# A fused attention and expert layer: the order of the router's and the stores' work is changed

**Profile.** How to read it: one execution, slowest core, us unless ns; L and a number is a source line. 1 busy time by engine, 2 the same in 40 slices (tenths; PEclk the granted TensorE clock), 3 DMA queues, 4 the chain that set the end, 5 groups by cost and what they waited for, 6 DMA issues and landing times.

```text
span 2010.2 us, 51416 instructions
## 1 busy us (share of the span) xinstructions
PE 1941.3 (97%) x17288; PEld 1681.1 (84%) x17288; DVE 1749.8 (87%) x4112; ACT 1612.1 (80%) x5095; POOL 1382.6 (69%) x2023
## 2 busy tenths in 40 slices
PE   5999999999999999999999999999999999999996
PEld 4888888888888888888888888888888888888885
DVE  6899888898898988888888989889888898898875
ACT  4887888888788887888878888787887888788775
POOL 7877766577756867657775686666767568665753
PEclk8999999999999999999999999999999999999999
DMA  5110211112311132221222122211222212221344
GB/s 206 59 54 20 69 59 52 60 46 78 93 61 49 46 93 80 64 60 39 84 85 70 59 66 73 80 49 62 72 69 75 64 54 64 72 88 49 101 131 150
DMA packets 84562, 145.99 MB, mean 73 GB/s; under 512 B 9808, under 2 KB 63184, under 8 KB 84176
## 3 DMA queue, kind: packets, MB, share of 16 engines
q1 hardware_dynamic: 78160, 125.93, 19.8%
q0 software_dynamic: 6144, 16.79, 2.6%
HBM read 102.05 MB, written 40.63 MB: 71 GB/s over the span
## 4 chain that ended last, share of the span: by engine, by line
PE 75%; DVE 12%; issue 6%; POOL 6%; ACT 1%; DMA 0%; POOLq 0%; DVEq 0%
PE ps_g L807 32%; PE ps_g L940 11%; PE ps_g L929 11%; PE ps_s L888 9%; PE ps_g L869 4%; DVE neg_max L1126 2%; PE ps_g L888 2%; DVE prob L1138 2%; PE ps_s L883 2%; POOL qk_rot L544 2%; POOL rms_inv L550 1%; PE ps_g L883 1%; DVE qk_cos L1110 1%; DVE qk_sin L1110 1%; POOL qk_rot L555 1%
## 5 line engine op out<-in xcount | busy, mean ns | idle before, releaser
L544 POOL TENSOR_TENSOR qk_rot<-qk_cos,qk_sin 128x128 f32<-128x128 f32 x1024 | 444.2, 464 | 514.3 <-PE ps_g L869 509.2
L807 PE MATMUL ps_g<-w_qkv,xn_t 128*128 128x384 f32 (+1 forms) x3072 | 638.1, 351 | 8.0 <-DVE w_qkv L1240 4.8
L807 PEld LDWEIGHTS ps_g<-w_qkv,xn_t 128*128 128x128 f32 x3072 | 524.1, 189 | 32.2 <-issue 22.6
L550 POOL TENSOR_TENSOR rms_inv<-ss,neg_half 128x8 f32<-128x8 f32 x256 | 422.8, 1652 | 0.0
L673 ACT ACTIVATE prob<-ps_s,neg_max 128x512 f32<-128x512 f32 (+2 forms) x768 | 417.5, 567 | 0.1
L681 ACT ACTIVATE prob_t<-ps_g 128x512 f32<-128x512 f32 (+2 forms) x768 | 395.8, 533 | 19.1 <-PE ps_g L929 14.8
L929 PE MATMUL ps_g<-ident,prob 128*128 128x128 f32 x2560 | 372.6, 275 | 19.0 <-DVE prob L1138 9.5
L929 PEld LDWEIGHTS ps_g<-ident,prob 128*128 128x128 f32 x2560 | 297.7, 141 | 46.7 <-DVE prob L1138 18.8
L555 POOL TENSOR_TENSOR qk_rot<-qk_rot,rms_inv 128x256 f32<-128x256 f32 x512 | 317.6, 641 | 20.1
L940 PE MATMUL ps_g<-prob_t,v 128*64 128x512 f32 (+3 forms) x2048 | 305.5, 440 | 3.3 <-ACT prob_t L681 2.3
L1126 DVE TENSOR_REDUCE neg_max<-ps_s 128x2 f32<-128x1024 f32 (+2 forms) x384 | 308.4, 859 | 0.0
(11 more groups left out here) (117 smaller groups left out, 3057.7 us busy)
## 6 DMA issues: line engine op xcount, KB each, us to landing
w_tile<-w_dram SPq DMA_DIRECT2D x120, 512.0 KB, 3.5
x_rows_s<-x_dram SPq DMA_DIRECT2D x120, 128.0 KB, 2.1
y_dram<-y_rows_s SPq DMA_DIRECT2D x120, 128.0 KB, 1.7
xin<-in_x SPq DMA_DIRECT2D x16, 512.0 KB, 4.1
out<-acc SPq DMA_DIRECT2D x15, 512.0 KB, 5.0
w_dram<-w_tile SPq DMA_DIRECT2D x8, 512.0 KB, 2.9
x_dram<-xn SPq DMA_DIRECT2D x2, 1920.0 KB, 17.8
y_back<-in_expert_t SPq DMA_DIRECT2D x8, 256.0 KB, 4.5
```

The costliest lines, as they stand in the source:

```text
L544: r = pool.tensor_tensor(rot[:, :, a, :], cos[:, :, a, :], sin[:, :, 1 - a, :], ALU.add)
L550: pool.tensor_tensor(rms_inv[:, ts[0]:ts[-1] + 1, :], ss[:, ts[0]:ts[-1] + 1, :], neg_half[:, :, :], ALU.pow).then_inc(s_pool_self, 1)
L807: r = pe.matmul(ps, lhs(a, c), rhs(b, c), start=(c == parts[0] and (a, b) == TERMS[0]), stop=(c == parts[-1] and (a, b) == TERMS[-1]))
```

**Timings so far.**

| What | Value |
|---|---|
| Time, median of 3 runs | 2012.45 us (2009.82 to 2012.68) |
| Profiled execution | 2012.0 us, span 2010.2 us |
| Granted TensorE clock, mean | 0.992 |
| TensorE matmuls, busy | 1941.3 us, 97% of the span |
| VectorE, busy | 1749.8 us, 87% |
| ScalarE, busy | 1612.1 us, 80% |
| GpSimd, busy | 1382.6 us, 69% |
| Chain that ended last | PE 75%, DVE 12%, issue 6%, POOL 6%, ACT 1% |

**Task.**

```python
xn = _layernorm(x)
x = x + _L0_attn_ref(xn, wqkv, wo, q_norm_w, k_norm_w) + _L0_ffn_ref(xn, gate_w, expert_w)

# attention: q, k, v of 16 heads; rmsnorm and rope on q and k
attn = jnp.einsum('bhtd,bhsd->bhts', q, k) * scale
attn = softmax(jnp.where(causal, attn, -jnp.inf))
out  = jnp.einsum('bhts,bhsd->bhtd', attn, v)   # then the output projection

# experts
scores = jnp.einsum('bsh,eh->bse', x, gate_w)
chosen = jnp.argmax(scores, axis=-1)
onehot = jax.nn.one_hot(chosen, 8)
y = x + jnp.einsum('bsef,bse->bsf', jnp.einsum('bsh,efh->bsef', x, expert_w), onehot)
```

**Patch.** Five things are moved or rewritten. SyncE's queue stores a tile of expert results in the unit after that of its gather of rows (the place at which ScalarE writes it), so the store of a batch's output no longer stands behind it. The choice of an expert is made by two reductions and three whole-tensor operations in place of a search per tile of rows, all in one place of one unit, and for batch 0 in unit 1 in place of unit 0. The expert rows are added in two halves, in two units. The ranks of a group are made one unit sooner, and the slot search is spread over three units. GpSimd's extra work (`row_deviations`, `split_weights`, `start_rows`) comes behind a wait for VectorE's first scaling of the probabilities in the unit, and behind the scatters and gathers.

```diff
         def ranks_in(u):
-            if u == U - PAIRS - 1:
-                return G - 1
-            return batch_of(u) // GROUP if live(u) and u % (GROUP * PAIRS) == PAIRS and u < U - PAIRS else None
+            return batch_of(u) // GROUP if live(u) and u % (GROUP * PAIRS) == PAIRS - 1 else None
         def slots_in(u):
-            return G - 1 if u == U - PAIRS else ranks_in(u - 1) if u < U - PAIRS else None
+            if u >= U - PAIRS:
+                return ranks_in(u - 1)
+            return ranks_in(u - 2)
...
         # SyncE, unit(u)
-                for i in sorted_tiles(u):
+                for i in tiles_before(u) + tiles_now(u):
                     store(i)
                     if i + DEPTH < G * NS:
                         fetch(i + DEPTH)
-                b = added_in(u)
-                if b is not None:
-                    for n, rows in enumerate(row_parts(b)):
-                        sp.wait_ge(s_y_added, b + 1 + n)
+                if added_in(u) and 1 in added_in(u)[1]:
+                    b = added_in(u)[0]
+                    for rows in row_parts(b):
+                        sp.wait_ge(s_y_added, 2 * b + rows.stop // 2)
                         sp.dma_start(out_rows[b][:, rows, :], acc[:, b % 4, rows, :]).then_inc(s_out_stored[b % 2], 16)
...
         # GpSimd, unit(u)
+                if scatters(u):
+                    scatter_rows(*scatters(u))
+                for b, ts in gathers(u):
+                    gather_rows(b, ts)
+                if live(u):
+                    pool.wait_ge(s_scaled_prob[1], u + 1)
                 if live(u) and pair_of(u) == STATS_PAIR and batch_of(u) + 1 < B:
                     row_deviations(batch_of(u) + 1)
                 if 0 <= u < E:
                     split_weights(u)
                 if live(u) and pair_of(u) in (0, START_PAIR):
                     start_rows(batch_of(u), pair_of(u))
-                if scatters(u):
-                    scatter_rows(*scatters(u))
-                for b, ts in gathers(u):
-                    gather_rows(b, ts)
...
-            def find_top(b):
-                dve.wait_ge(s_gate, NT * (b + 1))
-                for t in range(NT):
-                    r = dve.max(top[:, t, :], scores_g[:, t, :])
-                own(r)
-                for t in range(NT):
-                    r = dve.max_index(top_i[:, t, :], top[:, t, :], scores_g[:, t, :])
-                own(r)
-            def mark_chosen(b):
-                own(dve.tensor_copy(chosen[:, :], top_i[:, :, 0]))
-                at = b % GROUP * NT
-                for t in range(NT):
-                    r = dve.tensor_scalar(onehot[:, at + t, :], tile_no[:, 0:E], chosen[:, t:t + 1], None, ALU.is_equal)
-                own(r)
+            def choose(b):
+                dve.wait_ge(s_gate, NT * (b + 1))
+                own(dve.tensor_reduce(top[:, :], scores_g[:, :, :], AX.X, ALU.max))
+                own(dve.tensor_tensor(is_top[:, :, :], scores_g[:, :, :], top[:, :].unsqueeze(2).to_broadcast([P, NT, E]),
+                                      ALU.is_equal))
+                own(dve.tensor_tensor(is_top[:, :, :], is_top[:, :, :], below[:, :].unsqueeze(1).to_broadcast([P, NT, E]),
+                                      ALU.mult))
+                own(dve.tensor_reduce(chosen[:, :], is_top[:, :, :], AX.X, ALU.min))
+                at = b % GROUP * NT
+                own(dve.tensor_tensor(onehot[:, at:at + NT, :], below[:, :].unsqueeze(1).to_broadcast([P, NT, E]),
+                                      chosen[:, :].unsqueeze(2).to_broadcast([P, NT, E]), ALU.is_equal))
                 dve.tensor_copy(onehot_b[:, at * E:(at + NT) * E], onehot[:, at:at + NT, :].rearrange("p t e -> p (t e)"))\
                     .then_inc(s_onehot, 1)
...
-            def add_experts(b, rows):
-                dve.wait_ge(*back_sem(b))
-                dve.wait_ge(s_proj_added, PAIRS * b + (PAIRS if rows.stop == NT else PAIRS - 1))
+            def add_experts(b, half):
+                rows = slice(half * NT // 2, (half + 1) * NT // 2)
+                dve.wait_ge(*back_sem(b, half))
+                dve.wait_ge(s_proj_added, PAIRS * b + PAIRS - 1 + half)
...
         # VectorE, unit(u)
                     if pair_of(u) == CHOOSE_PAIR:
-                        find_top(b)
-                        if b == B - 1:
-                            mark_chosen(b)
-                if u == 0:
-                    find_top(0)
-                if live(u) and pair_of(u) == 0 and (u == 0 or batch_of(u) < B - 1):
-                    mark_chosen(batch_of(u))
+                        choose(b)
+                if u == 1:
+                    choose(0)
...
-                elif slots_in(u) is not None:
+                elif slots_in(u) is not None and slots_in(u) < G - 1:
                     find_slots(slots_in(u))
+                if ranks_in(u - 1) is not None and ranks_in(u - 1) < G - 1:
+                    find_first(ranks_in(u - 1))
+                if slots_in(u - 1) is not None and slots_in(u - 1) < G - 1:
+                    find_tiles(slots_in(u - 1))
                 if live(u):
                     scale_probs(u, 0)
...
                     take_rank(u)
-                    if ranks_in(u) < G - 1:
-                        find_first(ranks_in(u))
-                if slots_in(u) is not None and slots_in(u) < G - 1:
-                    find_tiles(slots_in(u))
```

More of the change, by code:

```diff
@@ L102, in block_program @@
         ln_rstd = sb("ln_rstd", [P, NT])
-        top = sb("top", [P, NT, 8])
-        top_i = sb("top_i", [P, NT, 8], U32)
+        top = sb("top", [P, NT])
+        is_top = sb("is_top", [P, NT, E])
+        below = sb("below", [P, E])
         chosen = sb("chosen", [P, NT])
@@ L283, in added_in @@
                 g, half = divmod(b, GROUP)
-                if u == (U + 1 + half if g == G - 1 else min(U, g * GROUP * PAIRS + (31 if g < G - 2 else 30) + 3 * half)):
-                    return b
+                last = U + 1 + half if g == G - 1 else min(U, g * GROUP * PAIRS + (31 if g < G - 2 else 30) + 3 * half)
+                if u == last:
+                    return b, (0, 1) if last >= U else (1,)
+                if u == last - 1 and last < U:
+                    return b, (0,)
             return None
@@ L398, in gathered, with back_sem @@
             return xn[:, b % GROUP, :, :] if b >= B - GROUP else y_back[:, :, :]
-        def back_sem(b):
-            return (s_y_last[b % GROUP], 16 * NT) if b >= B - GROUP else (s_y_back[b % 2], NT * loads(b))
+        def back_sem(b, half):
+            return (s_y_last[b % GROUP], 16 * NT) if b >= B - GROUP else (s_y_back[half], 8 * NT * (b + 1))
         def loads(i, of=2):
@@ L570, in gather_rows @@
                 if 1 <= b < B - GROUP:
-                    pool.wait_ge(s_y_added, b)
+                    pool.wait_ge(s_y_added, 2 * b)
                 for t in ts:
@@ L574, in gather_rows @@
                     pool.indirect_dma_start(gathered(b)[:, t, :], None, y_dram[g % 2],
-                                            bass.IndirectOffsetOnAxis(ap=at, axis=0)).then_inc(back_sem(b)[0], 16)
+                                            bass.IndirectOffsetOnAxis(ap=at, axis=0)).then_inc(back_sem(b, t // 2)[0], 16)
             def split_weights(n):
@@ L1218, in unit @@
                     take_rank(u)
-                    if ranks_in(u) < G - 1:
-                        find_first(ranks_in(u))
-                if slots_in(u) is not None and slots_in(u) < G - 1:
-                    find_tiles(slots_in(u))
[L1223 to L1226, removed]
+                if added_in(u):
+                    b, halves = added_in(u)
+                    for half in halves:
+                        add_experts(b, half)
                 if live(u):
@@ L1250, in _ @@
             dve.wait_ge(s_iota_dve, 1)
+            own(dve.tensor_scalar(below[:, :], tile_no[:, 0:E], float(-E), None, ALU.add))
             own(dve.tensor_scalar(thresholds[:, :], tile_no[:, 0:GT], float(P), None, ALU.mult))
```

**Effect.** The edit saved 1.8% of the run time.

The changed kernel takes 1976.03 us (median of 4 runs, 1975.56 to 1977.43) against 2012.57 us of the kernel before in the same series: 36.5 us less, a ratio of 0.9821 with a 95% interval of 0.9804 to 0.9838. The forecast was 1996 us, 16.5 us less, with a range of 1990 to 2003 us, so the direction held and the size was more than twice the forecast.

A forecast was written before the change was run, and what follows sets the result against it. TensorE was taken to bound the kernel, matmuls busy 97% of the span. Savings of 11.2, about 3 and 3 us made 17 us, with 1 us at most for added work and 1 us for reappearing gaps: 1996 us, range 1990 to 2003.

The forecast's parts named there:

- The chain from the store to TensorE: Six batch starts: late output store holds GpSimd 5.20 us, TensorE loses 2.26 us; queuing it a unit sooner takes 11.2 us off.
- The units that mark the experts: Six units delay VectorE's sorted rows 0.4 us each, the last group's search 2.0 us; about 3 us off.
- VectorE's spare time: In the expert choice VectorE sheds much work, but most of that was claimed to be slack; no size given.
- The slot search and the halves: Slot search in three units and the added halves: put 1 us at most into units with room.
- Unit 0: VectorE turns to ScalarE's row sums only after the choice, TensorE waits 8.12 us; choice in unit 1 takes 3 us off.
- The fear that GpSimd's wait would make rotations late: GpSimd's 1.39 us sum in 32 units, if wholly before needed rotations: 44 us outweigh the 17, time near 2040 us.

**Why the prediction had the sign right and the size wrong.**

**The main cause.** The largest part of the gain is GpSimd's new place for its extra work. That part alone brought the kernel before from 2011.94 to 1988.39 us, 23.5 us; the changed kernel without it took 1991.22 us, 15.2 of the 36.5 us more. The two numbers differ because the earlier store cures some of the same units. The new place does two things. With scatters and gathers put first, and no wait, the span fell by 14.5 us, because the gathers and the rotation behind them no longer stand behind the wait for a batch's late output store. The wait for VectorE's scaling took off another 8.3 us, because GpSimd's elementwise work then no longer runs beside VectorE's. By units, the gain of 36 us of span is in the main 17.4 us in the first two units of the groups (16 units, two batches), 16.6 us in the ninth and tenth, 5.8 us in the third and sixteenth and 4.8 us in the first sixteen units of the kernel; 8.1 us were lost in the eighth, eleventh and fourteenth, and 1.0 us in the last group.

**The chain from the store to TensorE: right in its links, wrong in its owner and its size.** The prediction said that a late output store holds GpSimd 5.2 us at the start of six batches, that rotations come late and TensorE loses 2.26 us, and that the earlier store takes 11.2 us off. The waits did vanish. But the earlier store alone gave 8.7 us (2003.2 us), as the freed sum then ran beside VectorE's marking of the experts and the six units kept 16.07 of some 16.7 us. On top of GpSimd's new order it gave 3.4 us of span at most. And the loss was larger than the wait: the first two units of the groups lost 17.4 us together (12.5 and 4.9), since three of the six waits were followed by a unit on a lower clock. The trace before had it, in the rows after the wait; columns are the stretch, its length, the busy time of TensorE, its weight loads, VectorE, ScalarE and GpSimd with instructions, and, third from the end, the granted clock.

```profile
1015.00:1018.00 3.00, 0.74 (x18) 0.51 (x18) 1.23 (x4) 1.68 (x6) 2.98 (x6) 1.00 0.31 87
1018.00:1021.00 3.00, 3.00 (x40) 3.00 (x34) 1.94 (x5) 0.37 (x1) 2.92 (x5) 0.61 0.02 5
1021.00:1024.00 3.00, 3.00 (x20) 2.65 (x18) 1.93 (x3) 2.01 (x9) 2.92 (x5) 0.82 0.03 12
```

TensorE stood for 2.26 us, and then its granted clock was 0.61 and 0.82 of full speed in the mean of two stretches of 3 us, so partly at the lower of its levels of 1.2 and 2.4 GHz. Its records call this busy, and the unit took 16.41 instead of 14.79 us.

**The units that mark the experts: the step that was most wrong.** The prediction took their loss from TensorE's recorded wait for the sorted rows, 0.4 us each, and 3 us in all with the last group. Cut by units, the ninth unit of a group was 1.77 us longer than an undisturbed one of 14.79 us and the tenth 0.96 us, 16.6 us over six groups, and all of it went; the last group became 1.0 us longer. Of the 1.77 and 0.96 us the wait for the scaling gives 0.7 and 0.4 us; choice, ranks, slot search and halves give nearly all of the rest, and 0.3 us of the ninth is the ranks, which only moved to the eighth. The list of waits shows little of it, because VectorE's lateness is spread over many matmuls that are recorded as busy.

**VectorE's spare time.** The prediction said that most of what VectorE sheds in the choice is slack. This failed for the same reason. In the ninth unit VectorE was busy for 15.67 of 16.56 us, and for the same unit now it is 13.27 of 14.80 us. An average of 87% hid single units without room.

**The slot search and the halves: not 1 us.** They were given 1 us of loss at most. The tile search ahead of the first scaling makes the eleventh unit of a group 0.8 to 1.2 us longer, 5.5 us over six groups, and the eighth, which now holds the ranks, 0.3 us longer. Against this the third unit and the sixteenth of a group are 0.6 and 0.4 us shorter in every kernel that adds the expert rows in halves, and in none that adds them whole, 5.8 us together; the prediction had no gain there.

**Unit 0: near in size, by luck.** Unit 0 became 2.6 us shorter, 20.53 to 17.95 us, where 3 us were forecast for the choice moved to unit 1. But with GpSimd's new order alone, and the choice still in unit 0, it took 19.03 us, and 18.64 us with the earlier store too. The four operations that mark the experts there took 2.67 us beside GpSimd's extra work and 0.63 us ahead of it, so the larger part of what the choice cost in unit 0 was again its meeting with GpSimd, and the move itself added 0.7 us. With the choice moved and GpSimd's old order, unit 0 took 19.20 us and unit 1 17.22 us, where it takes 13.59.

**What held.** The time fell, and the waits at the batch starts went. The fear that GpSimd's wait would make rotations late, up to 2040 us, did not come true: its wait gained.

**A small loss that was missed.** In the last group scatters come ahead of the sum and push it beside VectorE's second scaling; that unit, 121, grew from 15.09 to 17.10 us, and to 17.11 to 17.14 us in every other kernel with scatters first. In the changed kernel's timeline:

```profile
1850.01 3.38 DVE L1142 TENSOR_SCALAR prob<-prob,sum_inv 128x384 f32<-128x384 f32 x1
...
1850.64 1.29 POOL L598 TENSOR_TENSOR acc<-xin,xn 128x512 f32<-128x512 f32 x1
1851.89 1.81 POOL L548 TENSOR_TENSOR qk_rot<-qk_cos,qk_sin 128x128 f32<-128x128 f32 x4
```

One scaling of 128x384, 0.42 us where GpSimd rests, took 3.38 us under two kinds of GpSimd's work.

**What to carry to other kernels.**

In a kernel of many equal units, measure each unit's length on the engine that bounds it and compare it with the undisturbed one before adding up waits; here the waits that the prediction counted, 17 us, were about half of what was gained. When an engine waits for something late, first ask what stands behind it in its queue that did not need it: moving that work ahead was worth more than making the late thing earlier (2000.4 us, a ratio of 0.9924 to the kernel before, against 2003.2 us and 0.9955). Keep GpSimd's elementwise work away from VectorE operations on which TensorE waits, by a wait on them if GpSimd has time to spare (8.3 us of span here).

**What the runs showed of the hardware.**

Beside GpSimd's elementwise operations VectorE's can be slowed far beyond a share: two scalings took 2.13 us beside GpSimd's sum and 1.09 us apart from it in two kernels that differ by the wait alone, a single one 3.38 and 0.42 us, while the sum took 1.46 us beside the two scalings and 1.30 us apart. The Trainium skill, page "SBUF — State Buffer", section "Who interferes with whom", says that the two engines share one pair of ports, which one of them holds alone for a whole instruction, and that VectorE's `tensor_scalar` can take it in its two-port modes. The trace agrees for the scalings and for the four marking operations (2.53 us beside the sum, 0.63 us in a unit of the kernel with GpSimd's new order). In the 3.38 us one VectorE instruction was recorded as running across more than one GpSimd instruction, the sum and rotations behind it, which was not expected.

A standstill of TensorE was followed by a lower granted clock in three of the six batch starts of the kernel before, after 1.85, 1.89 and 2.26 us, at a cost of 1.6 us each, and not in the other three, after 1.69 to 1.79 us. The length alone did not decide it: in the last group of the same kernel 2.03 us were not followed by one, and with GpSimd's new order alone 1.70 us were.
